# Turning 112 tokens on TensorE in two row tiles of 64 and 48 tokens

**Trace summary.** The page is one execution under the profiler, slowest core; times in us unless marked ns, Lnnn a source line. Parts: engine busy times, 40 slices in busy tenths (PEclk is TensorE's granted clock), DMA queues, the critical chain, the costliest instruction groups (busy, mean ns, idle before and its releaser), DMA issues. The chain is left out here.

```text
span 5470.1 us, 259650 instructions
## 1 busy us (share of the span) xinstructions
PE 5353.0 (98%) x103671; PEld 4258.8 (78%) x103671; DVE 4235.9 (77%) x8904; ACT 4085.3 (75%) x9006; POOL 3946.8 (72%) x2071
## 2 busy tenths in 40 slices
PE   7999999999999999999999999999999999799998
PEld 5777777777777777777777777777777777688887
DVE  6888888888888888888888888888888888333333
ACT  6777777777777777777777777777777777465555
POOL 5888888888888888888888888888888888200000
PEclk9999999999999999999999999999999999899999
DMA  4555555555555555555555555555555555899998
GB/s 119 155 162 157 161 157 157 159 156 162 157 160 156 158 159 155 159 157 162 156 160 156 158 159 155 161 156 162 157 158 159 155 163 149 318 422 421 422 421 337
DMA packets 498781, 1049.55 MB, mean 192 GB/s; under 512 B 98354, under 2 KB 300066, under 8 KB 498722
## 3 DMA queue, kind: packets, MB, share of 16 engines
q1 hardware_dynamic: 498722, 1048.73, 60.3%
HBM read 521.93 MB, written 314.70 MB: 153 GB/s over the span
## 5 line engine op out<-in xcount | busy, mean ns | idle before, releaser
L307 POOL TENSOR_TENSOR lg<-lg,mx 113x784 f32<-113x784 f32 x1024 | 1543.9, 1508 | 348.1 <-DVE mx L621 347.1
L615 DVE TENSOR_TENSOR lg<-s_bank,bias 113x784 f32<-113x784 f32 x1024 | 993.0, 970 | 581.9 <-PE s_bank L388 518.0
L472 ACT ACTIVATE pT<-p_bank 98x784 f32<-98x784 f32 x1024 | 843.5, 824 | 624.9 <-PE p_bank L372 595.2
L621 DVE TENSOR_REDUCE mx<-lg 113x16 f32<-113x784 f32 x1024 | 993.5, 970 | 56.9
L372 PE MATMUL p_bank<-identity,lg 113*98 113x113 f32 x8192 | 961.5, 260 | 3.7 <-ACT ou L484 2.6
L372 PEld LDWEIGHTS p_bank<-identity,lg 113*98 113x98 f32 x8192 | 839.3, 127 | 93.3 <-issue 56.5
L280 POOL TENSOR_TENSOR rs<-tok_var,minus_half 112x14 f32<-112x14 f32 x261 | 676.2, 2591 | 227.8 <-DVE tok_var L573 216.0
L295 POOL TENSOR_TENSOR acc<-acc,usq 112x896 f32<-112x896 f32 x256 | 747.8, 2921 | 0.0
L887 ACT ACTIVATE y<-bbank,c_col,a_col 128x256 f32<-128x256 f32 x812 | 457.6, 564 | 296.4 <-PE bbank L849 259.1
L388 PEld LDWEIGHTS s_bank<-kB,qT 32*49 32x49 f32 x32768 | 384.7, 118 | 358.0 <-issue 285.2
L956 DVE TENSOR_TENSOR yo<-bbank,xr 128x512 f32<-128x512 f32 x392 | 266.5, 690 | 468.3 <-PE bbank L864 264.5
(11 more groups left out here) (107 smaller groups left out, 9378.2 us busy)
## 6 DMA issues: line engine op xcount, KB each, us to landing
xr<-x_rec SPq DMA_DIRECT2D x58, 3584.0 KB, 25.2
x_rec<-rec SPq DMA_DIRECT2D x256, 784.0 KB, 5.3
va<-vv SPq DMA_DIRECT2D x1024, 192.0 KB
xs<-in_x SPq DMA_DIRECT2D x256, 392.0 KB, 4.9
rec<-in_x SPq DMA_DIRECT2D x256, 392.0 KB, 4.4
rden<-rden_rows SPq DMA_DIRECT2D x256, 392.0 KB
out<-yo SPq DMA_DIRECT2D x56, 1792.0 KB, 17.2
va<-vv SPq DMA_DIRECT2D x512, 8.0 KB
```

The source lines that it names most:

```text
L307: nc.gpsimd.tensor_tensor(lv, lv, mx[d % 2][:, :, None].to_broadcast([QR, NH * GP, N]), ALU.subtract).then_inc(shifted, 1)
L472: nc.scalar.activation(pT[d % 2][:, :].rearrange("p (w n) -> p w n", n=N), p_bank[0:N2, :, :].rearrange("p g (w n) -> p (g w) n", n=64)[:, ...
L615: nc.vector.tensor_tensor(lg[d][:, :, :, :], s_bank[0:QR, :, 0:GP * N2].rearrange("p j (g e) -> p j g e", g=GP), bias[:, :, None, :].to_br ...
L621: nc.vector.tensor_reduce(mx[d % 2][:, :], lg[d][:, :, :, :].rearrange("p j g (h m) -> p (j g h) m", m=N), AX_X, ALU.max).then_inc(max_rea ...
```

**Old kernel.**

- median of three runs: 5466.32 us
- profiled execution, its own time: 5472.23 us
- span of the profile: 5470.1 us
- TensorE matmul (PE) busy: 5353.0 us, 98%
- TensorE weight load (PEld) busy: 4258.8 us, 78%
- VectorE (DVE), ScalarE (ACT), GpSimd (POOL) busy: 4235.9, 4085.3, 3946.8 us
- 2200 to 2600 us: PE, PEld busy: 399.32, 313.83 us
- 2200 to 2600 us: DVE, ACT, POOL busy: 341.17, 313.27, 339.96 us
- last turn of phase a starts at: 4678.4 us

**Task.**

```python
o = attention_in_windows(_ln_c(x), w_q, w_k, w_v, rel_bias) @ w_o + b_o
x = x + o
t = tokens(x)
Wx = batch_norm(_ln_t(t) @ W.T) * gamma + beta
def step(yt, wx_t):
    yt = jax.nn.sigmoid(wx_t + yt @ V)
    return yt, yt
t = t + scan(step, zeros, Wx)
```

**Modification.** Each turn now runs at once, in the place of its second part. Every transpose of 112 tokens becomes two: tokens 0 to 63 on the array's rows 0 to 63 into the first bank, tokens 64 to 111 on rows 64 to 111 into the second. A turn waits until both banks are free, and counts two on its semaphore at its end. A semaphore that nobody waits for is raised at its start. The two copies by ScalarE read one bank each and write the same tile as before, in another order; the u product waits for both copies.

```diff
+IMAGE_ROWS = [(0, 4), (4, 7)]
 ...
-                wait_bank(pe, s, use)
+                if part == 1 or what not in ("xT", "x2T"):
+                    wait_bank(pe, s, use)
 ...
                 if what == "xT":
                     pe.wait_ge(xn_ready, strip + 1)
-                    for t in range(lo, hi):
-                        mm = nc.tensor.transpose(dst[:, (t - lo) * PW:(t - lo + 1) * PW], xn[:, t, :],
-                                                 identity[0:PW, 0:PW])
+                    if part == 0:
+                        return
+                    wait_bank(pe, s, use - 1)
+                    mm = turn(xn[:, :, :])
 ...
                 elif what == "x2T":
-                    pe.wait_ge(evac["o"], 2 * strip + part + 1)
-                    for t in range(lo, hi):
-                        mm = nc.tensor.transpose(dst[:, (t - lo) * PW:(t - lo + 1) * PW], rec[1 - par][:, t, 0:C],
-                                                 identity[0:PW, 0:PW])
+                    if part == 0:
+                        return
+                    wait_bank(pe, s, use - 1)
+                    pe.wait_ge(evac["o"], 2 * strip + 2)
+                    mm = turn(rec[1 - par][:, :, 0:C])
                 else:
-                    pe.wait_ge(evac["x2T"], 2 * strip + part + 1)
+                    pe.wait_ge(evac["x2T"], 2 * strip + 2)
 ...
-                mm.then_inc(psum[what], 1)
+                mm.then_inc(psum[what], 2 if what in ("xT", "x2T") else 1)
+
+            def turn(tokens):
+
+                pe.sem_inc(turn_begun, 1)
+                for t in range(WS):
+                    for i, (lo, hi) in enumerate(IMAGE_ROWS):
+                        rows = slice(NW * lo, NW * hi)
+                        mm = nc.tensor.matmul(h_bank[i][:, NW * (hi - lo) * t:NW * (hi - lo) * (t + 1)], tokens[rows, t, :],
+                                              identity[rows, rows], is_transpose=True, start=True, stop=True,
+                                              skip_group_check=True, tile_position=(64 * i, 0))
+                return mm
 ...
-                    ins = nc.scalar.activation(xT[:, :, lo * WS:hi * WS],
-                                               src[:, 0:(hi - lo) * PW].rearrange("p (n w) -> p w n", w=NW), ACT.Copy)
+                    ins = nc.scalar.activation(xT[:, :, :].rearrange("p w (t r) -> p w t r", t=WS)[:, :, :, lo:hi],
+                                               src[:, 0:(hi - lo) * PW].rearrange("p (t r w) -> p w t r", w=NW, t=WS),
+                                               ACT.Copy)
 ...
-                    ins = nc.scalar.activation(x2T[:, lo * PW:hi * PW], src[:, 0:(hi - lo) * PW], ACT.Copy)
+                    ins = nc.scalar.activation(x2T[:, :].rearrange("p (t k) -> p t k", t=WS)[:, :, NW * lo:NW * hi],
+                                               src[:, 0:(hi - lo) * PW].rearrange("p (t k) -> p t k", t=WS), ACT.Copy)
```

More of the change, by code:

```diff
@@ L149, in phase_a @@
         shifted = sem("shifted")
+        turn_begun = sem("turn_begun")
         t_psum = sem("t_psum")
```

**Forecast.** TensorE was taken to bound the strips, about 18.3 us each. Saving 1.50 - 2 x 0.53 = 0.44 us a strip, 113 us over 256 strips, with phase b untouched, gave 5353 us, range 5280 to 5470 us.

**After the run.** Change in run time: +12.5%.

The change makes the kernel slower by 12.6%: 6160.22 us (median of four runs, 6121.16 to 6164.87) against 5465.73 us, a ratio of 1.1255 with a 95% interval of 1.1209 to 1.1302. The forecast was 5353 us, faster. The four executions differ by up to 44 us, those of before by 5 us.

What follows compares the result with a forecast made beforehand.

Steps and rivals of the forecast that it cites:

- The saving: Two turns per strip on TensorE, 1.50 us together, become seven pairs each at 61 ns, 0.43 us a turn before waits.
- The term for waits: At each turn, 0.1 us added as an estimate for the extra semaphore instruction and both banks having to be free.
- the later copies of x: ScalarE's first copy starts at 0.53 us instead of 0.43; TensorE's scores, products and transposes before v and u cover that.
- 113 us faster: Sum over 256 strips at 0.44 us saved each, with phase b untouched; faster by over 0.2% had chance 0.76.
- Spare time on the other engines: In phase a, VectorE and GpSimd have some 15% to spare, more than the change can ask for.
- The way to a slower kernel that the prediction named: In the turns, tile loads run serially, unhidden: 116 ns a pair, 0.32 us more a strip, about 5548 us; slower: 0.16.
- the two loads that it compared: Rise from 127 to 141 ns between 98 and 128 columns, read as a load holding its port about 55 ns.

**Why the prediction was wrong.**

- **The main cause, which the prediction did not have at all, is the place and length of the loop's code on TensorE.** The 28 extra transposes and their loads in each pass, with two semaphore instructions, and the 85 extra instructions ahead of the loop made the loop of phase a touch, by the count, eight blocks of 256 instructions instead of seven. With eight, TensorE stands still about 4.2 us at the loop's top in some passes (42 times in 3000 us, 175.9 us in all), while blocks are brought in again (672 packets on the instruction queue instead of 41), and the clock granted is then 0.58 on average for ten microseconds, which costs another 3.7 us (10.2 us from the loop's top to the second batch's scores, against 6.5 us in a run without stalls). Shown twice: the changed kernel with 140 idle instructions far ahead of the loop, so that it touches seven blocks, took 5510.4 us instead of 6160.2; the kernel before with the same 140 instructions, so that its loop touches eight, took 6165.5 instead of 5469.3. That the place of the code decides is shown; that it does so by the number of blocks is the reading that fits all five places tried, and why eight are too many stays open.
- **The Trainium skill** (Runtime: NRT & Kernel Launch, section Instruction fetch mechanics) has TensorE's instruction memory as a FIFO of 128 KiB, 2048 instructions, refilled in blocks of 16 KiB. The packets of 16.4 KB, and the gaps at distances that are multiples of 256 instructions, agree with the blocks. By that size eight blocks would just fit; the runs have seven that stay and eight that do not, and none shows why. The section also has a taken branch to a place outside the current window of two pages as a stall, until the page is fetched; there the measurement decides: a loop of 1597 instructions jumped back without a refetch, with 41 packets in the whole run.
- **The saving was mis-sized at the ends of a turn.** The prediction divided a turn's whole time by seven steps and scaled it with the columns: 61 ns a pair, and 0.43 us for a turn that took 0.77 or 0.73 us. The pairs themselves do follow each other in 62 to 63 ns, in the run without stalls. But the ends of a turn do not shrink with its steps: 0.08 us from the first pair to the second, and 0.17 us from the last pair to the next group. So a turn took 0.56 us, and the two turns gave 0.36 us a strip, where 0.64 us (1.50 - 2 x 0.43) was counted. That the pair came out so near is partly luck: the 0.95 ns a column of the sum had the ends in it, and the steps alone, 96 ns for 112 columns, would have made 55 ns for 64.
- **The term for waits was too small.** It put 0.1 us on each turn, 0.2 us a strip, for the semaphore instruction and for both banks being free. The increment costs nothing (5465.8 us with it alone in the kernel before, 5466.1 without). The wait for both banks cost 0.33 us ahead of the first turn and 0.11 us ahead of the second, and the two groups behind the turns took 0.08 us more. Each turn now starts behind a copy by ScalarE: the first 0.07 to 0.25 us behind the end of the copy of q, ahead of whose end it began before, and the second 0.20 to 0.36 us behind the end of the second copy of the normalized x. With that copy of q put earlier, the first turn came 0.19 us sooner; the second wait is read from the traces alone. The forecast looked for the later copies of x only at the products that read them, and not at the second turn, which needs both banks.
- **Without any stall the changed kernel is therefore not 113 us faster but 41 us slower** (5510.4 against 5469.3). The steps around the turns come to a loss of 0.16 us a strip. With small gains in other groups a strip grew by 0.09 us on average (18.09 to 18.18 us in the timelines), 24 us in 256 strips. Another 8 us are the 140 idle instructions of that run, which put off the first turn from 25.7 to 33.9 us; some 9 us are not assigned.
- **Spare time on the other engines was no sign of freedom.** The prediction read 15% idle on VectorE and GpSimd as room to spare. ScalarE's order is what counts around the turn: with its copy of q put ahead of the square of u, the step ahead of the first turn shrank by 0.19 us, the one from the scores to the next products grew by 0.31 us as TensorE waited for the exponential, and the kernel took 5577.4 us instead of 5510.4.
- **The way to a slower kernel that the prediction named**, loads that run one after the other at 116 ns a pair, did not happen: the pairs followed at 62 to 63 ns and the turns became shorter. Its 55 ns for a load should have been about 60 by the two loads that it compared (14 ns more for 30 columns more), which changes nothing here.

**What to carry to other kernels.**

Count the instructions of a hot loop on each engine, and look at the instruction queue's packets in the page: a change that adds instructions, in the loop or anywhere ahead of it, can move the loop across a block boundary, and the price here was 12%, with the kernel's work unchanged when idle instructions alone did it. A stall marked "issue" at a loop's top, together with more packets on the instruction queue, was the mark of it here, and idle instructions put ahead of the loop test it without touching the loop. Where two buffers alternate, a step that needs both at its start gives up the overlap that the alternation was for; take the end of the later copy from the trace before counting on the shorter step. And when a group of instructions is scaled, take the step between two starts inside it, and count its two ends apart, as they may not shrink.

**What the runs showed of the hardware that was not expected.**

- The same loop costs 5510, 6160 or 7058 us with 140, no or 40 idle instructions ahead of it: where code lies is a size of its own.
- One standstill of about 4 us at the loop's top costs almost as much again afterwards, 3.7 us: the clock granted was 0.50 for 8.7 us behind the stall shown.
- Two transposes in row tiles of 64 and 48 tokens followed the pair before them in 62 to 63 ns, where one of 112 tokens took 95 to 96 ns; the ends of a turn, 0.25 us together, hardly changed.
